# A two-pass layer-norm, gated scan and Fourier kernel: another order of VectorE, SyncE and the opening, 64-column scan steps, and a second scan round of 13 steps

## The diff under test

- SyncE: the load of gate octet 1, first half, is issued ahead of the last gate store; the second group's states are copied (`replicate_states(1, ...)`) after the loads of octet 6, second half, and around those of octet 7's first half; the bias rows are loaded ahead of the tiles `x(0, 1)`.
- VectorE: `scan_slot` ahead of `sum_zrow`; `combine` one slot earlier and at the end of the slot; in the first slots `gate_logits` at their beginning.
- ScalarE, GpSimd: `copy_even` after the scan's tanh, `combined_high` and `combined_low` one slot earlier.
- TensorE, opening: bias sums ahead of the first product, one token-scale product a slot later.
- Scan: the stationary matrix of a step is the group's 64 columns of `scan_a`; the second round has 13 steps, the compare looks at step 13, and the branch moves three slots up. If it is taken, each further round has 16 steps.

```diff
@@ -16,6 +16,8 @@
 CHUNK = 16
 GROUP = SEQ // 2
 LANES = GROUP // CHUNK
+SECOND = 13
+STEPS = CHUNK + SECOND
 ROWS = P // 2
 FOLD = 2
 STAGE = 2 * FOLD
@@ -61,7 +63,7 @@
 A_WRITTEN, B_WRITTEN, B_LAST = 5, 7, OCTETS - 2
 
 SCAN_FIRST = (70, 5)
-SCAN_CHECK = tuple(n + 2 * CHUNK for n in SCAN_FIRST)
+SCAN_CHECK = tuple(n + STEPS for n in SCAN_FIRST)
 SCAN_BRANCH = tuple(n + 3 for n in SCAN_CHECK)
 SCAN_SPLIT = tuple(n + 1 for n in SCAN_BRANCH)
 
@@ -95,7 +97,7 @@
 def scan_place(n, first):
 
     j = n - first if isinstance(n, int) else -1
-    return (j // CHUNK, j % CHUNK) if 0 <= j < 2 * CHUNK else None
+    return (j // CHUNK, j % CHUNK) if 0 <= j < STEPS else None
 
 
 def pair_at(n):
@@ -426,6 +428,9 @@
                 if dynamic or v + 2 < OCTETS:
                     sp.wait_ge(s_bn, v * 8 + 4 * q + 12)
                     load_x(v + 2, q, s_xl)
+                if not dynamic and v == OCTETS - 1 and q == 1:
+                    sp.wait_ge(s_gst[0], 16 * OCTETS)
+                    load_gate(1, 0)
                 sp.wait_ge(s_gsig, v * 8 + 4 * q + 4)
                 sp.dma_start(gate_v[v, q], gate_sb[:, q]).then_inc(s_gst[q], 16)
 
@@ -437,8 +442,8 @@
             sp.dma_start(x_sb[:, 0, 2:4], x_v[0, 0][:, 2:4]).then_inc(s_xl[0], 16)
             sp.dma_start(turned_sb[0][:, 0:2], xt_v[0, 0][:, 0:2]).then_inc(s_xtfirst, 16)
             sp.dma_start(turned_sb[0][:, 2:4], xt_v[0, 0][:, 2:4]).then_inc(s_xtl[0], 16)
+            sp.dma_start(bias_rep[:], bias_rows[:, 0]).then_inc(s_brow[0], 16)
             load_x(0, 1, s_xl)
-            sp.dma_start(bias_rep[:], bias_rows[:, 0]).then_inc(s_brow[0], 16)
             load_turned(0, 1)
             for q in range(2):
                 sp.wait_ge(s_bn, 4 * q + 4)
@@ -489,11 +494,12 @@
                 sp.dma_start(out_v[v, q], out_sb[:, q]).then_inc(s_bst[q], 16)
 
             def second_pass(v, q):
-                if isinstance(v, int) and v == 0:
-                    sp.wait_ge(s_gst[q], 16 * OCTETS)
-                else:
+                if before(v, 1):
                     sp.wait_ge(s_v, v * 8 + 4 * q + 4)
-                load_gate(v + 1, q)
+                    load_gate(v + 1, q)
+                elif q == 1:
+                    sp.wait_ge(s_gst[1], 16 * OCTETS)
+                    load_gate(1, 1)
                 if before(v, 1):
                     store_result(v - 1, q)
                 sp.wait_ge(s_bnorm, v * 8 + 4 * q + 4)
@@ -501,12 +507,13 @@
 
             for v in range(6):
                 second_pass(v, 0)
-                if v == 5:
-                    sp.wait_ge(s_split[1], 1)
-                    replicate_states(1, 0)
                 second_pass(v, 1)
+            sp.wait_ge(s_split[1], 1)
+            replicate_states(1, 0)
+            second_pass(6, 0)
             replicate_states(1, 1)
-            with sp.Fori(6, OCTETS - 1) as v:
+            second_pass(6, 1)
+            with sp.Fori(7, OCTETS - 1) as v:
                 second_pass(v, 0)
                 second_pass(v, 1)
             for v in (OCTETS - 2, OCTETS - 1):
@@ -637,11 +644,11 @@
                 act.wait_ge(s_flag[g], 1)
                 changed = act.value_load(flag[g][0:1, 0:1])
                 with act.If(changed > 0):
-                    with act.Fori(2, LANES) as r:
+                    with act.Fori(2, LANES + 1) as r:
                         again = act.value_load(flag[g][0:1, 0:1])
                         with act.If(again > 0):
                             for s in range(CHUNK):
-                                scan_tanh(g, r * CHUNK + s + 1, s)
+                                scan_tanh(g, r * CHUNK + SECOND - CHUNK + s + 1, s)
                             act.wait_ge(s_flag[g], r)
                             act.sem_inc(s_round_act[g], 1)
 
@@ -671,6 +678,8 @@
                     gate_weight_high(0)
                     gate_weight_high(1)
                 scan_slot(0, n)
+                if isinstance(n, int) and pair_at(n - 1) is not None:
+                    copy_even(pair_at(n - 1))
                 if exists(n + 2):
                     hi(n + 2, k + 2)
                 if isinstance(n, int) and n == -2:
@@ -690,10 +699,8 @@
                 if isinstance(n, int) and n in WEIGHTS_HIGH:
                     frequency_weights_high(WEIGHTS_HIGH.index(n))
                 split_slot(0, n)
-                if isinstance(n, int) and pair_at(n - 1) is not None:
-                    copy_even(pair_at(n - 1))
-                if isinstance(n, int) and pair_at(n - 3) is not None:
-                    combined_high(pair_at(n - 3))
+                if isinstance(n, int) and pair_at(n - 2) is not None:
+                    combined_high(pair_at(n - 2))
 
 
             def b_hi(n, k):
@@ -854,8 +861,8 @@
                     fold_rows(ROW_FOLDS.index(n))
                 if isinstance(n, int) and n in COLUMN_FOLDS:
                     fold_columns(COLUMN_FOLDS.index(n))
-                if isinstance(n, int) and pair_at(n - 3) is not None:
-                    combined_low(pair_at(n - 3))
+                if isinstance(n, int) and pair_at(n - 2) is not None:
+                    combined_low(pair_at(n - 2))
 
 
             def residual(n, k, v):
@@ -1128,7 +1135,7 @@
                 nc.vector.tensor_tensor(zh_sb[rows, g, :, s + 1::CHUNK], h_sb[rows, :, s::CHUNK],
                                         del_sb[rows, :, s + 1::CHUNK], ALU.mult).then_inc(s_hd[g], 1)
 
-            def scan_next_round(g):
+            def scan_next_round(g, compared):
 
                 rows = scan_rows(g)
                 last = h_sb[rows, :, CHUNK - 1::CHUNK]
@@ -1139,12 +1146,12 @@
                                             del_sb[rows, :, 0:1], ALU.mult)
                 nc.vector.tensor_tensor(zh_sb[rows, g, :, CHUNK::CHUNK], last[:, :, 0:LANES - 1],
                                         del_sb[rows, :, CHUNK::CHUNK], ALU.mult).then_inc(s_hd[g], 1)
-                nc.vector.tensor_copy(ends[rows], last)
-
-            def scan_compare(g, r):
+                nc.vector.tensor_copy(ends[rows], h_sb[rows, :, compared::CHUNK])
+
+            def scan_compare(g, r, compared):
 
                 rows = scan_rows(g)
-                nc.vector.tensor_tensor(differ[rows], h_sb[rows, :, CHUNK - 1::CHUNK], ends[rows],
+                nc.vector.tensor_tensor(differ[rows], h_sb[rows, :, compared::CHUNK], ends[rows],
                                         ALU.not_equal).then_inc(s_dscan[g], 1)
                 dve.wait_ge(s_dscan[g], r)
                 nc.vector.tensor_reduce(n_differ[rows, g:g + 1], differ[rows].rearrange("p q l -> p (q l)"),
@@ -1159,15 +1166,15 @@
             def scan_until_settled(g):
                 changed = dve.value_load(flag[g][0:1, 0:1])
                 with dve.If(changed > 0):
-                    with dve.Fori(2, LANES) as r:
+                    with dve.Fori(2, LANES + 1) as r:
                         again = dve.value_load(flag[g][0:1, 0:1])
                         with dve.If(again > 0):
-                            scan_next_round(g)
+                            scan_next_round(g, CHUNK - 1)
                             for s in range(CHUNK):
-                                dve.wait_ge(s_h[g], r * CHUNK + s + 1)
+                                dve.wait_ge(s_h[g], r * CHUNK + SECOND - CHUNK + s + 1)
                                 if s + 1 < CHUNK:
                                     scan_product(g, s)
-                            scan_compare(g, r)
+                            scan_compare(g, r, CHUNK - 1)
                             scan_flag(g, r)
 
             def state_low(g, i):
@@ -1187,12 +1194,12 @@
                 if at:
                     r, s = at
                     dve.wait_ge(s_h[g], r * CHUNK + s + 1)
-                    if s + 1 < CHUNK:
+                    if s + 1 < (CHUNK, SECOND)[r]:
                         scan_product(g, s)
                     elif r == 0:
-                        scan_next_round(g)
+                        scan_next_round(g, SECOND - 1)
                     else:
-                        scan_compare(g, 1)
+                        scan_compare(g, 1, SECOND - 1)
                 if isinstance(n, int) and n == SCAN_CHECK[g] + 1:
                     scan_flag(g, 1)
 
@@ -1303,7 +1310,8 @@
                     prepare_gate_weights()
                 if isinstance(n, int) and n == 1:
                     dve.wait_ge(s_gbias, 1)
-                    gate_logits(0, 0, 0)
+                if isinstance(n, int) and 1 <= n < 8:
+                    gate_logits(n - 1, n - 1, 0)
                 if isinstance(n, int) and n == 3:
                     projection_bias()
                 if isinstance(n, int) and n == SCAN_BRANCH[0]:
@@ -1314,8 +1322,6 @@
                     token_scale(v * 2 + (k + 3) // 4, (k + 3) // 4 % 2)
                 if exists(n + 2) and not (isinstance(n, int) and n == -1):
                     scaled(n + 2, (k + 2) % 8, v if k < 6 else v + 1)
```

(25 more changed lines are left out.)

## What the kernel has to compute

```python
# x: 8 x 2048 x 512; state 16; every weight float32
def block(x):
    xn = layernorm(x) * ln_gamma + ln_beta
    delta = sigmoid(xn @ w_delta + b_delta)          # 512 -> 16
    B_t = xn @ w_in + b_in                           # 512 -> 16
    gate = sigmoid(xn @ w_gate + b_gate)             # 512 -> 512
    h = 0
    for t in range(2048):                            # the scan
        h = tanh(h * delta[:, t] @ A + B_t[:, t]); hs[t] = h
    return (hs @ C) * gate + x
def ffn(x):
    return real(ifft(fft(x) @ (w_re + 1j * w_im))) + bias
x = layernorm(x + block(x))
out = layernorm(x + ffn(x))
```

## Baseline

| | |
|---|---|
| time, median of 3 | 896.43 us (895.88 to 899.83) |
| profiled execution | 897.3 us, its span 895.3 us |
| busy: PE / DVE / POOL / ACT | 851.6 / 747.7 / 576.0 / 558.3 us |
| granted TensorE clock, mean | 0.994 |
| HBM traffic | 139.53 MB read, 67.11 MB written |

### One profiled run, no edit

The page is one execution under the profiler, slowest core; times in us unless marked ns, Lnnn a source line. Parts: engine busy times, 40 slices in busy tenths (PEclk is TensorE's granted clock), DMA queues, the critical chain, the costliest instruction groups (busy, mean ns, idle before and its releaser), DMA issues.

```text
span 895.3 us, 16597 instructions
## 1 busy us (share of the span) xinstructions
PE 851.6 (95%) x5074; PEld 454.6 (51%) x5106; DVE 747.7 (84%) x1513; ACT 558.3 (62%) x1066; POOL 576.0 (64%) x906
## 2 busy tenths in 40 slices
PE   7899999999889999999989999997999999999996
PEld 4444444454445555555445555543555555555553
DVE  8888888989998887887779999986788888888883
ACT  4344443633444444544458888886788887887887
POOL 4566665787754546566656666664777776776782
PEclk9999999999999999999999999999999999999999
DMA  8578898776656567777265757565778667667743
GB/s 305 190 272 318 311 321 305 263 262 230 233 186 239 188 235 265 253 242 277 80 205 186 246 183 244 185 226 175 250 235 275 219 234 256 238 230 234 257 168 141
DMA packets 94190, 209.53 MB, mean 234 GB/s; under 512 B 3760, under 2 KB 5040, under 8 KB 90160
## 3 DMA queue, kind: packets, MB, share of 16 engines
q1 hardware_dynamic: 93840, 208.49, 67.7%
q10 hardware_dynamic: 288, 0.27, 0.1%
HBM read 139.53 MB, written 67.11 MB: 231 GB/s over the span
## 4 chain that ended last, share of the span: by engine, by line
PE 53%; POOL 13%; issue 13%; DVE 11%; DMA 6%; ACT 4%; POOLq 0%; another core or an unknown queue 0%; DVEq 0%; SPq 0%; ACTq 0%
PE bank L1495 14%; PE bank L1496 14%; PE bank L1498 13%; POOL lo_sb L786 5%; DMA x_sb<-x 4%; PE bank L1466 4%; PE bank L1578 3%; PE bank L1651 2%; DVE bn L1212 2%; DVE xs_sb L1244 1%; PE bank L1558 1%; POOL diag L781 1%; DVE gsum_sb L1259 1%; POOL rstd L874 1%; POOL x_sb L865 1%
## 5 line engine op out<-in xcount | busy, mean ns | idle before, releaser
L786 POOL TENSOR_TENSOR lo_sb<-xs_sb,hi_sb 128x512 f16<-128x512 f32 x128 | 150.3, 1174 | 145.4 <-ACT hi_sb L545 145.4
L865 POOL TENSOR_TENSOR x_sb<-x_sb,gate_sb 128x512 f32<-128x512 f32 x120 | 153.5, 1279 | 83.3 <-DMA x_sb<-x 66.9
L1495 PE MATMUL bank<-wg_hi,hi_sb 128*128 128x512 f16 x508 | 192.6, 379 | 6.4 <-DVE gsum_sb L1259 3.7
L1495 PE MATMUL bank<-w_re_sb,hi_sb 128*128 128x512 f16 x512 | 195.9, 383 | 2.4 <-DVE w_ring L1369 1.8
L1496 PE MATMUL bank<-w_re_sb,hi_sb 128*128 128x512 f16 x512 | 195.8, 382 | 0.0
L1496 PE MATMUL bank<-wg_lo,hi_sb 128*128 128x512 f16 x508 | 192.2, 378 | 0.0
L545 ACT ACTIVATE hi_sb<-xs_sb 128x512 f16<-128x512 f32 x128 | 80.5, 629 | 164.1 <-DVE xs_sb L1244 159.5
L1498 PE MATMUL bank<-w_re_sb,lo_sb 128*128 128x512 f16 x512 | 131.4, 379 | 0.0
L1498 PE MATMUL bank<-wg_hi,lo_sb 128*128 128x512 f16 x508 | 130.4, 379 | 0.0
L1249 DVE SCALAR_TENSOR_TENSOR lo_sb<-bank,hi_sb 128x512 f16<-128x512 f32 x128 | 88.5, 692 | 50.0 <-ACT hi_sb L705 46.7
L713 ACT ACTIVATE norm_sb<-x_sb,lift_bias,rstd 128x512 f32<-128x512 f32 x128 | 103.2, 806 | 30.7 <-POOL lift_bias L878 23.7
(11 more groups left out here) (198 smaller groups left out, 1336.4 us busy)
## 6 DMA issues: line engine op xcount, KB each, us to landing
x_sb<-x SPq DMA_DIRECT2D x63, 1024.0 KB, 6.5
gate_dram<-gate_sb SPq DMA_DIRECT2D x32, 1024.0 KB, 5.4
out<-out_sb SPq DMA_DIRECT2D x31, 1024.0 KB, 5.3
gate_sb<-gate_dram SPq DMA_DIRECT2D x30, 1024.0 KB, 7.0
out_sb<-x_turned SPq DMA_DIRECT2D x16, 1024.0 KB, 7.3
norm_sb<-x_turned SPq DMA_DIRECT2D x15, 1024.0 KB, 7.3
w_ring<-gate_dram SPq DMA_DIRECT2D x2, 1024.0 KB, 10.0
x_sb<-x SPq DMA_DIRECT2D x2, 512.0 KB, 5.8
```

Of the source, the lines that this page charges most:

```text
L786: pool.tensor_tensor(lo_sb[:, k % 4], xs_sb[:, k % 2], hi_sb[:, k % 4], ALU.subtract).then_inc(s_lo, 1)
L865: pool.tensor_tensor(x_sb[:, k // 4, k % 4], x_sb[:, k // 4, k % 4], gate_tile(n, k), ALU.add).then_inc(s_v, 1)
L1495: nc.tensor.matmul(dst, hi_sb[:, slot_of, t], w_hi[:, t], start=(t == 0), stop=False)
```

## Expected

The prediction took the second half as bound by TensorE with holes, VectorE also delaying it around the first group's scan. Gains of 4 + 5 + 3 + 2.5 + 1.5 = 16 us, less 2 for moved waits, gave 14: 882 us, range 874 to 891.

## On the chip

New time over old: 0.9952, so close to no change.

| | before | after |
|---|---|---|
| median | 897.43 us (895.6 to 901.95) | 893.91 us (891.2 to 896.12) |
| ratio | | 0.9952, 95% interval 0.9939 to 0.9965 |
| profiled span | 895.3 us | 892.8 us |

What follows compares the result with a forecast made beforehand.

Steps and rivals of the forecast that it cites:

- Narrowing to 64 columns costs nothing: Scan steps: narrowing the stationary to 64 columns leaves the moving columns as they are, so it changes nothing.
- The gate loads give 9 us: SyncE's gate loads, issued before the waits that held them: 4 us back at the turn, 5 at the second hole.
- the turn of the passes: Between the two passes, 450 to 460 us: gate load queued behind the last gate store; 4 us expected back.
- the second hole: Near 612 to 625 us: gate load queued behind the split of the second group's states; 5 us expected back.
- Product before zrow (`sum_zrow`), combining a slot earlier: 3 us: VectorE in the scan: shorter TensorE waits for scan products and zrow, part reappearing because VectorE is nearly full; 3 us.
- Six steps fewer: 2.5 us: Scan: six steps dropped, one step's two passes taking 0.68 us with overlap; at most 4 us, counted as 2.5.
- The prediction's 905 us for that case: States not settled bit for bit at step 13: another 16-step round, over 18 us a group, about 905 us; slower 0.07.
- The opening gives 1.5 us: Opening: token-diagonal product one slot later hides most of TensorE's 2.3 us wait; 1.5 us, some perhaps returned by the bias sum.

## Looking back

### Why the prediction was wrong

**The main cause.** The change holds two large parts that work against each other. Narrowing the stationary matrix of a scan step from 128 to 64 columns made the steps dearer and ate most of what the new order of the loads gained. With the 128 columns back the changed kernel took 883.07 us (0.981 of the kernel before) where the changed one took 893.91; the 64 columns alone in the kernel before took 909.34 us against 897.96 (1.011); the load order alone took 885.16 us (0.985). A third pair, the changed kernel with one product of the opening put back, took 894.34 us with 64 columns and 885.58 with 128. So the 64 columns cost 8.8 to 11.4 us.

**"Narrowing to 64 columns costs nothing": the step that failed.** The prediction put this term at nothing because the moving columns stay at 128. The matmul itself did stay much the same: 394 ns at the median before and with the 64 columns alone, 402 in the changed kernel. What changed is the hand-over. With 128 columns the step's weight load begins 0.21 us ahead of its matmul, while the matmuls before it still run. With 64 it begins with its matmul; the weight loads stand idle for 0.42 us ahead of it instead of 0.12, and for 0.37 us ahead of the next full-width load, which had followed at once. The overlap that was lost is 0.27 us a step net: from the products before the step to the one after it, 2.01 us instead of 1.74, in every step of the second group. PE is busy all the time there, so this is paid in full: four tiles of the second pass took 15.8 us instead of 14.7, and 29 steps make 7.8 us. At the last tile (by the start of ScalarE's `b_hi` copy in it, the mark used for tiles of the second pass below), giving the 128 columns back is worth 10.84 us: 8.27 in the second pass and 2.57 in the first, where PE also waits for VectorE and part of the cost is hidden.

The Trainium skill, "TensorEngine Tiling (Array Packing)", section "Key Properties", says that changing the tiling mode drains TensorE; the list of modes in its section "Available Configurations" has 128x64 beside 128x128. By that rule each lone narrow step pays twice, going in and coming out; the trace agrees, with its gaps of 0.42 and 0.37 us. That the gaps are a drain is the page's word; the traces show the waits, their size and that they come and go with the 64 columns.

**"The gate loads give 9 us": right in mechanism, too small.** SyncE held a 1 MB load of gate values behind the last gate store at the turn of the passes, and another, with a load of `x`, behind the split of the second group's states. With the load order alone changed, 4.3 us came back at the turn, near 450 us (forecast 4), and 7.7 at the second hole, near 620 us (forecast 5): 12.0 us. Another 1.8 us came after tile 80 of the second pass, and its cause is open: over the same tiles kernels with the new order gained 0.25 to 2.1 us, and one with the old order 0.6. At the last tile it is 14.4 us, by the times 1.5% (1.2 to 1.8). It did not need the shorter scan: with 16 steps and the split in its old slot the second hole was closed too.

**"Product before zrow (`sum_zrow`), combining a slot earlier: 3 us": 1 us at most.** With VectorE's scan product moved ahead of its zrow sums, TensorE's waits for scan products fell from 7.0 to 4.2 us, and its waits for zrow rose from 3.9 to 6.9. Those for the gate logits rose from 3.7 to 5.3. VectorE was busy 8.7 to 9.9 of every 10 us from 230 to 290 us and 7.4 to 8.5 from 290 to 350, so for the first half of the scan it was nearly full and the order chose which wait was seen. The prediction had named this risk and still counted 3 us. By the starts of ScalarE's gate sigmoid in the first pass, the changed kernel was 2.78 us late at tile 0 and 2.90 at tile 68, so up to there the two ran alike. Up to tile 127 it lost 1.9 us more, and that is the 64 columns: the 64 columns alone lost 2.5 over the same tiles. With the 128 columns back the changed kernel gained 1.0 us there, the first group's three dropped steps among it, but two near twins of it, which differ only in the opening, gained 0.2 and lost 0.1. So the amount is between nothing and 1 us.

**"Six steps fewer: 2.5 us": 1.1 to 2.4 us.** With 128 columns, the changed kernel against the one with the load order alone: it stands 2.5 us behind at tile 28 of the second pass and 1.1 us behind at tile 56, so the second group's three steps fewer gained about 1.4 us (1.1 and 1.2 in the two near twins). The first group's have no amount of their own; they are part of the 1.0 us above. In the profiled execution the states had settled by step 13: the trace after holds 116 passes of scan matmuls, two for each of 58 steps, 29 a group. Nor do the 20 times of the changed kernel, 891.20 to 896.12 us, leave room for the branch that would have cost over 18 us. One execution of four of the kernel with the 128 columns back, which also compares at step 13, took 2257.72 us; whether the branch ran in it is open, and before the 13 steps are relied on it should be found out. The prediction's 905 us for that case is not the sum of its terms either: 882 and 18 a group make 900 for one group and 918 for both.

**"The opening gives 1.5 us": wrong in sign.** Issuing the token-scale product one slot later was to hide most of a wait of 2.3 us for the token diagonal; the wait was still 2.5 us. The changed kernel's first sigmoid is 2.8 us late and that stays through the first pass. Putting the token-scale product back into slot 1 changed nothing in the time (894.34 us against 893.91). From the start of centring the gate weights on VectorE to the gate sigmoid of tile 16, the changed kernel took 66.94 us and the old order 64.27; 1.6 us of it is what a kernel with the old opening took longer when its granted clock fell (65.86 us, at 0.78 from 28 to 32 us). A further 0.8 to 1.1 us appears in each of the four kernels whose VectorE waits for the gate logits at the head of the slot, with the next tile's scaling behind them, and not with the logits back (65.94 us). With one execution each, and a time that did not change when the logits went back (883.97 us), this is likely, not shown. Why the clock fell in six executions of eight is open; the kernel before had a wait of 2.3 us near 28 us and no fall. VectorE's first work on the small weights began at 4.2 to 4.9 us in all five traces with the bias rows loaded early, and at 3.3 to 3.5 in the three others; why is open too.

**The sum.** At the last tile of the second pass, load order -14.42, 64 columns +10.84, opening +2.90, and -2.16 left for six steps and the rest: -2.84 us against the kernel before (the rest is the difference, not measured by itself, though the 1.1 to 2.4 us of the six steps would fill it). These starts are of one execution of each kernel. The forecast was -14.

### What to carry to other kernels

A small matmul between large ones is priced by its neighbours: compare the time from the last large matmul before it to the first after it, not its own duration, and keep its stationary the shape of theirs. Whether several narrow ones in a row would pay was not tried here. A queue that issues in program order deserves the first look when a hole ends with a load: a wait in front of a load cost 4.3 us in one place and 7.7 in another here, and moving the loads needed no other change. Where an engine is 90% busy, a new order of its work can swap one wait for another, as 2.8 us of one wait became 3.0 of the next here; count it as nothing unless work is taken away. And read every execution's time, not only the median: one of four that takes 2257.72 us hardly moves it.

### What the runs showed of the hardware

- A float32 weight load of 64 columns took 134 ns, one of 128 columns 190 ns; the matmul of 128 moving columns took 394 ns at the median with either (402 with 64 columns in the changed kernel).
- With a lone 64-column step the weight loads stood idle for 0.42 us before its own load (0.12 with 128 columns) and for 0.37 us before the next 128-column load (none with 128), 0.27 us net a step, in every step of the second pass. Over the 37 places where the profile counts it in the kernel with the 64 columns alone, the idle time before the steps is 14.9 us.
- Near 28 us, after waits of PE of 2.0 to 3.9 us, the granted clock of 28 to 32 us was 0.65 to 0.89 in some executions and 0.99 or 1.00 in others; the old opening had both, after a wait of 2.0 us each time (and 1.00 after one of 2.3). Where it fell there (0.78), tile 16 came 1.6 us later.
